# An eight-expert mixture kernel in fp32: DVE's third residual and masking, and ACT's store of the gates, put earlier in their engines' order

## The chip, the cores and the metric

The kernel runs on one core of a Trainium2 chip. The metric is device time in microseconds (us) of one execution. TensorE is called PE, VectorE DVE, ScalarE ACT, GpSimd POOL and SyncE SP.

## The reference

Four layers with residuals, over x of 128 batches x 32 steps x 128 features (4096 rows of 128), with a condition of 128 x 128. All in fp32.

```python
# layer 0: gated linear recurrence over the 32 steps
f, i = sigmoid(x @ W_f.T + b_f), sigmoid(x @ W_i.T + b_i)
f, i = f / (f + i + EPS), i / (f + i + EPS)
c = cumsum(log(f + EPS))
h = cumsum(exp(c[-1] - pad(c)[:-1]) * i * (x @ W_h.T + b_h)) + exp(c) * cond
x = x + h
# layer 1: 2 shared experts (4 chunks of 128), 8 routed experts with the top 2 gates
for k in shared:  acc += (silu(x @ s_w1[k].T) * (x @ s_w3[k].T)) @ s_w2[k].T / 2
for e in routed:  acc += (gelu(x @ r_w1[e].T) * gates[:, e]) @ r_w2[e].T
x = x + acc / 4
# layer 2: modulated linear layer
x = x + ((x * ys) @ weight) * d
# layer 3: base layer plus a rank-8 layer that depends on the batch
x = x + x @ base + (x @ x_a) @ x_b
```

## The kernel before

The activations lie transposed, features on the 128 partitions and rows along the free dimension. The 4096 rows are worked in five tiles (`TILES`) of 512, 1024, 1024, 1024 and 512 columns; the work from the first to the last chunk of a tile is called a stage, 0 to 4. In a stage t, PE runs over twelve chunks k: four of the shared experts (a product z and a second product g each) and eight routed experts (a product z each). `fill` makes these products, and `collect` adds the second matrix's product into the accumulator `acc`, three chunks later (`LAG`). ACT takes the silu or gelu of each z (L408), DVE multiplies it with g (L669) or with the expert's gates (L666, `multiply`).

Beside this the stage does the tail of the tile before: DVE scales and adds the accumulator (`second_residual`, `modulate`), PE makes the modulated product after chunk 4 (`modulated`), DVE multiplies it with d and adds x2 (`third_residual`, L705 and L708, into x3), PE makes the rank product (`rank_products`, L942, after chunk 6, in stage 4 after chunk 7), DVE masks it to each batch's own eight columns (`mask_rank`, L717, into um), PE makes the last product (`last_products`, L852 and L942, after chunk 8, in stage 4 after chunk 9), ACT copies it out (`output`, L446). It also does layer 0 and the routing of the tiles ahead, whose gates DVE computes at the end of a stage.

The gates go from DVE's table through PE (a transpose, `transpose_gates`, between chunks 1 and 2) to ACT (`store_gates`, L398, into gates_T); SP writes gates_T to HBM and reads it back spread over all partitions, one transfer for each expert (g_rows, and w_sb for the last two).

All products go through three PSUM pairs in turn. The table `USES` fixes their order; a product may start when the product three places before it in the table has been read (`take_pair` waits for `drained`). In stages 1 to 3 a part of the table reads: z1 g1 gates z2 g2 z3 g3 z4 mod z5 z6 rank z7 z8 last z9; in stage 4: z4 mod z5 z6 z7 rank z8 z9 last z10 z11; in stage 0: c1 z1 g1 gates z2 g2 z3 g3 h z4. So z3 waits for the store of the gates, h for DVE's multiply of chunk 2, stage 4's z7 for the third residual's first operation, and the last product for the masking. Each engine works off its own program in the order in which it is written, waiting for semaphores; there is no scheduler.

Of the kernel before, what the change touches and what calls it, by code (L numbers as in the profile page):

```python
# [47 lines left out]
GATES_AT, MOD_AT = 2, 4  # L48

RANK_AT = (6, 6, 6, 6, 7)  # L50
# [30 lines left out]
def build(nc, xT, w0, w1, w2, w3, cond, condT, wr, vec, rbias, outT, gates_dram):  # L81
    with ExitStack() as ctx:
# [165 lines left out]
        def wait_filled(eng, name):  # L248
            s, n = PLACE[name]
            eng.wait_ge(filled[s], n + 1)  # L250
            return pair[s], drained[s]

        def wait_drained(eng, name):
            s, n = PLACE[name]
            eng.wait_ge(drained[s], n + 1)
# [7 lines left out]
        def split_count(t, k):  # L263

            return (t - 1) * len(SPLIT) + SPLIT.index(k) + 1
# [94 lines left out]
        def _(a):  # L360
# [33 lines left out]
            def store_gates(t):  # L394
                ps, read = wait_filled(a, f"gates{t}")
                if t > 0:
                    a.wait_ge(gates_out, 16 * t)
                nc.scalar.copy(gates_T[0:routes[t].w, :], ps[0:routes[t].w, 0:P]).then_inc(read, 1)  # L398

            def activate(t, k):  # L400
                n = TILES[t][1]
                ps, read = wait_filled(a, f"z{t}.{k}")
                old = (t, k - 4) if k >= 4 else (t - 1, k + NK - 4)
                if old[0] >= 1 and old[1] in SPLIT:
                    a.wait_ge(hid_lo, split_count(*old))
                elif old[0] >= 0:
                    a.wait_ge(chunk_done, old[0] * NK + old[1] + 1)
                nc.scalar.activation(act[:, k % 4, 0:n], ps[:, 0:n], ACT.Silu if k < NS else ACT.Gelu).then_inc(read, 1)  # L408
# [56 lines left out]
            for t in range(NT):  # L465
                if t + 1 < NT:
                    a.preload_act_table_set("natural_log_exp_and_others")
                    reciprocal(t + 1)
                a.preload_act_table_set("silu_and_others")
                for k in range(NS):  # L470
                    activate(t, k)
                    if k == (2 if t == 0 else 1) and t + 1 < NT:
                        add_eps(t + 1)
                    if k == GATES_AT:
                        store_gates(t)
                a.preload_act_table_set("gelu_and_others")
                for k in range(NS, NK):
                    if t == 0 and k == 4:
                        ps, read = wait_filled(a, "h")
                        nc.scalar.activation(hT[:, :], ps[:, 0:B], ACT.Gelu,  # L480
                                             bias=vec_sb[:, V_B1:V_B1 + 1]).then_inc(read, 1)
                    activate(t, k)
                    if t > 0 and k - 1 in SPLIT:
                        round_hidden(t, k - 1)
                    if k == 6 and t + 2 < NT:
                        round_first_input(t + 2)
                    if t == 0:
                        if k == XA_AT:
                            generated("xa", XA[:, :], V_B2)
                        if k == XB_AT:  # L490
                            generated("xb", XB, V_B2 + RANK)
                        if k == XBT_AT:
                            ps, read = wait_filled(a, "xbT")
                            nc.scalar.copy(XBT[:, :], ps[:, :]).then_inc(read, 1)
                        if k in (7, 8):
                            round_w1(k - 7)
                        if k == 10:
                            a.wait_ge(wd_in, 16)
                            c = slice((SPLIT[0] - NS) * P, (SPLIT[-1] + 1 - NS) * P)
                            nc.scalar.copy(wd_hi[:, :], wd_sb[:, c]).then_inc(wd_rounded, 1)  # L500
                    if k == 8 and t + 1 < NT:
                        round_input(t + 1)
                    if k == LAST_AT[t] and t > 0:
                        output(t - 1)
                    if k == SIGMOID_AT and t + 1 < NT:
                        a.preload_act_table_set("sigmoid_and_others")
                        scores(t + 1)
                        if t + 2 < NT:
                            gates(t + 2)
                        a.preload_act_table_set("gelu_and_others")  # L510
# [6 lines left out]
        def _(v):  # L517
# [141 lines left out]
            def multiply(t, k):  # L659
                n = TILES[t][1]  # L660
                wait_drained(v, f"z{t}.{k}")
                h = act[:, k % 4, 0:n]
                if k >= NS:
                    e = k - NS
                    v.wait_ge(gates_in[e], 16 * (t + 1))
                    nc.vector.tensor_tensor(h, h, gate_rows[e][:, 0:n], ALU.mult).then_inc(gated, 1)  # L666
                    return
                ps, read = wait_filled(v, f"g{t}.{k}")
                nc.vector.scalar_tensor_tensor(out=h, in0=ps[:, 0:n], scalar=0.5, in1=h, op0=ALU.mult,  # L669
                                               op1=ALU.mult).then_inc(read, 1)  # L670
# [80 lines left out]
            for t in range(NT):  # L751
                more = t + 1 < NT
                if t > 0 and more:
                    normalise(t + 1)
                for k in range(NK):
                    multiply(t, k)
                    if t > 0 and k - 1 in SPLIT:
                        split_hidden(t, k - 1)
                    if t == 1 and k == 5:
                        v.wait_ge(wd_rounded, 1)  # L760
                        c = slice((SPLIT[0] - NS) * P, (SPLIT[-1] + 1 - NS) * P)
                        nc.vector.tensor_tensor(wd_lo[:, :], wd_sb[:, c], wd_hi[:, :].bitcast(F32),
                                                ALU.subtract).then_inc(wd_split, 1)
                    if t == 0 and k == 2:
                        v.wait_ge(w0_rounded, 1)
                        nc.vector.tensor_tensor(w0_lo[:, :], w0_sb[:, :], w0_hi[:, :].bitcast(F32),
                                                ALU.subtract).then_inc(w0_split, 1)
                    if t > 0:
                        if k == 0:
                            second_residual(t - 1)  # L770
                        if k == 1:
                            modulate(t - 1)
                        if k == MOD_AT + 1:
                            third_residual(t - 1)
                        if k == RANK_AT[t] + 1:
                            mask_rank(t - 1)
                    if t == 0:
                        if k == 0:
                            candidate(1)
                        if k == 1:  # L780
                            normalise(1)
                    if more:
                        if k == (3 if t == 0 else 1):
                            scan_initial(t + 1)
                        if k == (4 if t == 0 else 2):
                            scan_scaling(t + 1)
                        if k == (5 if t == 0 else 3):
                            add_initial(t + 1)
                        if k == (5 if t == 0 else 4):
                            weigh(t + 1)  # L790
                        if k == 6:
                            accumulate(t + 1)
                        if k == 7:
                            first_residual(t + 1)
                        if k == 8 and t + 2 < NT:
                            split_first_input(t + 2)
                        if k == 9:
                            split_input(t + 1)
                        if k == SIGMOID_AT:
                            route_first(t + 1)  # L800
                            if t + 2 < NT:
                                sum_gates(t + 2)
                            route_second(t + 1)
                        if k == SIGMOID_AT + 1 and t + 2 < NT:
                            candidate(t + 2)
                        if k == SIGMOID_AT + 2:
                            route_gates(t + 1)
                    if t == 0 and k in (9, 10):
                        split_w1(k - 9)
# [292 lines left out]
```

## Time and profile before

| what | value |
|---|---|
| median of 3 runs | 255.81 us (254.98 to 255.87) |
| profiled execution, its own time | 255.76 us |
| its span, first to last instruction | 253.8 us |
| PE busy, DVE busy, ACT busy | 94%, 78%, 57% of the span |
| stages 0, 1, 2, 3, 4 and the end begin at about | 23, 59, 115, 167, 211 and 245 us |
| mean granted TensorE clock | 0.98 |

Busy time is summed over an engine's instructions; the span is what the hardware profiler recorded between the first and the last. Time that an engine stands still is put down to the last thing it waited for. PE's end times are modelled, and its weight loads (PEld) are shown apart.

### The profile page before, as it was taken

How to read it: one execution, taken by the hardware profiler on the slowest of the kernel's cores; microseconds unless marked ns; L12 is line 12 of the kernel's file. 1: busy time of each engine (PE TensorE's matmuls, PEld its weight loads, DVE VectorE, ACT ScalarE, POOL GpSimd, SP SyncE). 2: the span in 40 equal slices, each digit the busy share in tenths (PEclk: the TensorE clock that was granted, in tenths of full speed). 3: DMA queues.
4: the chain of work that ended last, by engine and by line, in shares of the span. 5: the costliest groups of instructions: out<-in, count | busy, mean ns of one | idle time of the engine just before them, and what ended most of it. 6: DMA issues, size and time to landing. Idle time of an engine off the chain costs nothing.

```text
span 253.8 us, 2593 instructions
## 1 busy us (share of the span) xinstructions
PE 239.7 (94%) x863; PEld 152.2 (60%) x863; DVE 197.6 (78%) x293; ACT 143.8 (57%) x179; POOL 10.7 (4%) x36
## 2 busy tenths in 40 slices
PE   7839799999999999999999999999999999999885
PEld 2334256664675658886755568877556587655443
DVE  2796989679997999799979869969466689737463
ACT  2938458999453476895522668855233596433331
POOL 7700000000000000000000000000000000000000
PEclk9965999999999999999999999999999999999999
DMA  6970062000049401000494020001950020091021
GB/s 183 396 293 0 1 224 89 24 0 0 3 112 376 178 0 41 4 0 0 106 374 189 0 83 0 3 0 52 376 239 0 4 83 0 3 289 41 0 83 44
DMA packets 9164, 24.69 MB, mean 97 GB/s; under 512 B 1344, under 2 KB 2368, under 8 KB 9024
## 3 DMA queue, kind: packets, MB, share of 16 engines
q1 hardware_dynamic: 8832, 24.26, 26.5%
q10 hardware_dynamic: 288, 0.27, 0.3%
q8 instruction: 7, 0.11, 0.2%
q14 instruction: 5, 0.04, 0.1%
q0 software_dynamic: 32, 0.00, 0.0%
HBM read 22.31 MB, written 2.23 MB: 97 GB/s over the span
## 4 chain that ended last, share of the span: by engine, by line
PE 82%; DVE 12%; ACT 3%; issue 2%; DVEq 0%; ACTq 0%
PE pair L846 31%; PE acc L852 18%; PE pair L852 12%; PE acc L846 8%; PE pair L942 5%; PE pair L874 3%; PE pair L967 1%; DVE act L666 1%; PE acc L972 1%; DVE act L669 1%; DVE fp L556 1%; ACT act L408 1%; DVE h_lo L677 1%; PE pair L1052 1%; ACT L449 1%
## 5 line engine op out<-in xcount | busy, mean ns | idle before, releaser
L408 ACT ACTIVATE act<-pair 128x1024 f32<-128x1024 f32 (+1 forms) x60 | 51.7, 862 | 74.8 <-PE pair L846 69.0
L852 PE MATMUL acc<-act,wd_sb 128*128 128x512 f32 x122 | 58.5, 592 | 0.0
L666 DVE TENSOR_TENSOR act<-act,g_rows 128x1024 f32<-128x1024 f32 (+1 forms) x30 | 30.2, 1008 | 27.2 <-ACT act L408 24.9
L846 PE MATMUL pair<-xs_hi,w_hi 128*128 128x512 f32 x112 | 48.7, 504 | 0.8 <-DVE w_lo L604 0.5
L846 PE MATMUL pair<-xs_hi,w_lo 128*128 128x512 f32 x112 | 36.2, 392 | 0.0
L846 PE MATMUL pair<-xs_lo,w_hi 128*128 128x512 f32 x112 | 35.9, 390 | 0.0
L852 PEld LDWEIGHTS acc<-act,wd_sb 128*128 128x128 f32 x122 | 23.0, 189 | 17.7 <-issue 14.9
L846 PEld LDWEIGHTS pair<-xs_hi,w_hi 128*128 128x128 f32 x112 | 20.4, 189 | 18.7 <-issue 13.1
L669 DVE SCALAR_TENSOR_TENSOR act<-pair,act 128x1024 f32<-128x1024 f32 (+1 forms) x20 | 20.1, 1003 | 5.9 <-PE pair L846 3.3
L846 PEld LDWEIGHTS pair<-xs_hi,w_lo 128*128 128x128 f32 x112 | 21.0, 188 | 6.0 <-issue 1.7
L846 PEld LDWEIGHTS pair<-xs_lo,w_hi 128*128 128x128 f32 x112 | 21.0, 188 | 4.8
L677 DVE TENSOR_TENSOR h_lo<-act,h_hi 128x1024 fp32r<-128x1024 f32 (+1 forms) x20 | 21.7, 1086 | 0.1
L852 PE MATMUL pair<-X,post 128*128 128x512 f32 x32 | 17.8, 662 | 1.3 <-ACT gates_T L398 1.3
L417 ACT CAST h_hi<-act 128x1024 fp32r<-128x1024 f32 (+1 forms) x20 | 18.7, 934 | 0.5 <-PE acc L852 0.2
L852 PE MATMUL pair<-post,w_sb 128*128 128x512 f32 x28 | 13.6, 602 | 0.9 <-DVE post L717 0.9
L666 DVE TENSOR_TENSOR act<-act,w_sb 128x1024 f32<-128x1024 f32 (+1 forms) x10 | 10.1, 1007 | 4.2 <-ACT act L408 4.1
L846 PE MATMUL acc<-h_lo,wd_hi 128*128 128x512 f32 x35 | 11.4, 395 | 0.1
L846 PE MATMUL acc<-h_hi,wd_hi 128*128 128x512 f32 x35 | 11.3, 392 | 0.0
L846 PE MATMUL acc<-h_hi,wd_lo 128*128 128x512 f32 x35 | 11.2, 390 | 0.0
L852 PE MATMUL pair<-X,w_sb 128*128 128x512 f32 x18 | 9.6, 675 | 1.1 <-DMA X<-xT 1.1
L852 PEld LDWEIGHTS pair<-X,post 128*128 128x128 f32 x32 | 6.0, 208 | 6.6 <-issue 2.5
L852 PEld LDWEIGHTS pair<-post,w_sb 128*128 128x128 f32 x28 | 5.1, 189 | 7.9 <-issue 5.0
(167 smaller groups left out, 332.6 us busy)
## 6 DMA issues: line engine op xcount, KB each, us to landing
g_rows<-gates_dram SPq DMA_DIRECT2D x18, 512.0 KB, 6.5
g_rows<-gates_dram SPq DMA_DIRECT2D x12, 256.0 KB, 4.1
w_sb<-gates_dram SPq DMA_DIRECT2D x6, 512.0 KB, 9.2
X<-xT SPq DMA_DIRECT2D x3, 512.0 KB, 10.3
outT<-post SPq DMA_DIRECT2D x3, 512.0 KB, 2.6
w_sb<-w SPq DMA_DIRECT2D x1, 1088.0 KB, 9.5
post<-w SPq DMA_DIRECT2D x2, 512.0 KB, 6.0
w_sb<-gates_dram SPq DMA_DIRECT2D x4, 256.0 KB, 4.7
```

The lines of the kernel that those rows point to most:

```text
L408: nc.scalar.activation(act[:, k % 4, 0:n], ps[:, 0:n], ACT.Silu if k < NS else ACT.Gelu).then_inc(read, 1)
L417: nc.scalar.copy(h_hi[:, i, 0:n], act[:, k % 4, 0:n]).then_inc(hid_hi, 1)
L449: a.preload_act_table_set("natural_log_exp_and_others")
L556: nc.vector.tensor_tensor(l.steps(l.fp), by_batch(l.F), by_batch(l.Sum[:, 0:l.n]), ALU.mult).then_inc(f_normed, 1)
L666: nc.vector.tensor_tensor(h, h, gate_rows[e][:, 0:n], ALU.mult).then_inc(gated, 1)
L669: nc.vector.scalar_tensor_tensor(out=h, in0=ps[:, 0:n], scalar=0.5, in1=h, op0=ALU.mult, op1=ALU.mult).then_inc(read, 1)
L677: nc.vector.tensor_tensor(h_lo[:, i, 0:n], act[:, k % 4, 0:n], h_hi[:, i, 0:n].bitcast(F32), ALU.subtract).then_inc(hid_lo, 1)
L846: mm = nc.tensor.matmul(ps[:, c], w, x[:, c], start=first and w is w_hi and x is x_hi, stop=last and x is x_lo)
L852: mm = nc.tensor.matmul(ps[:, c], w, x[:, c], start=first, stop=last)
L874: mm = nc.tensor.matmul(ps[:, i * NE:(i + 1) * NE], X[:, (t0 + i) * P:(t0 + i + 1) * P], wr_sb[:, 0:NE], start=False, stop=(i == r.nt - 1))
L942: mm = nc.tensor.matmul(ps[:, c], w[:, g * P:(g + 1) * P], x[:, c], start=first, stop=last)
L967: mm = nc.tensor.matmul(ps[:, r * B:(r + 1) * B], w3_sb[:, c:c + P], hT[:, :], start=True, stop=True)
```

## The change

In `third_residual` and `mask_rank` nothing changes, but DVE runs them before the multiply of the same chunk and not after it. On ACT `store_gates` runs before the silu of chunk 2 and not after it (in stage 0, where an `add_eps` follows that silu, the store is now ahead of both). PE, SP and POOL keep their instructions and their order.

```diff
@@ ACT
                 for k in range(NS):
+                    if k == GATES_AT:
+                        store_gates(t)
                     activate(t, k)
                     if k == (2 if t == 0 else 1) and t + 1 < NT:
                         add_eps(t + 1)
-                    if k == GATES_AT:
-                        store_gates(t)
@@ DVE
                 for k in range(NK):
+                    if t > 0 and k == MOD_AT + 1:
+                        third_residual(t - 1)
+                    if t > 0 and k == RANK_AT[t] + 1:
+                        mask_rank(t - 1)
                     multiply(t, k)
                     if t > 0 and k - 1 in SPLIT:
                         split_hidden(t, k - 1)
...
                             second_residual(t - 1)
                         if k == 1:
                             modulate(t - 1)
-                        if k == MOD_AT + 1:
-                            third_residual(t - 1)
-                        if k == RANK_AT[t] + 1:
-                            mask_rank(t - 1)
```

ACT in stage 0, around the third silu (L408 silu, L398 the store of the gates, L387 the add of epsilon for the next tile):

```order
 L469 ACT_TABLE_LOAD
-L408 ACTIVATE act<-pair 128x512 x3
+L408 ACTIVATE act<-pair 128x512 x2
+L398 COPY gates_T<-pair 32x128
+L408 ACTIVATE act<-pair 128x512
 L387 ACTIVATE fp<-fp,eps_c 128x32x32
-L398 COPY gates_T<-pair 32x128
 L408 ACTIVATE act<-pair 128x512
```

The store stood behind the third silu and the add of epsilon, and now stands ahead of both.

DVE in stage 4, chunks 3 to 8 (L669 and L666 are the multiplies of a chunk, L705 and L708 the third residual, L677 the low half of a split hidden chunk, L717 the masking):

```order
 L669 SCALAR_TENSOR_TENSOR act<-pair,act 128x512 x2
-L666 TENSOR_TENSOR act<-act,g_rows 128x512 x2
+L666 TENSOR_TENSOR act<-act,g_rows 128x512
 L705 TENSOR_TENSOR post<-pair,dT 128x1024
 L708 TENSOR_TENSOR post<-post 128x1024
-L666 TENSOR_TENSOR act<-act,g_rows 128x512 x2
-L677 TENSOR_TENSOR h_lo<-act,h_hi 128x512
-L666 TENSOR_TENSOR act<-act,g_rows 128x512
+L666 TENSOR_TENSOR act<-act,g_rows 128x512 x3
 L677 TENSOR_TENSOR h_lo<-act,h_hi 128x512
 L717 TENSOR_TENSOR post<-pair,own 128x1024
+L666 TENSOR_TENSOR act<-act,g_rows 128x512
```

The third residual passes the multiply of chunk 5, and the masking passes the multiply of chunk 8 and the split of chunk 7.

DVE in stage 3, chunks 5 to 7 (L582 and L587 belong to layer 0 of the next tile; stage 2 has the same with wider tiles):

```order
 L582 TENSOR_TENSOR Cb<-Cb,Gb 128x512
-L666 TENSOR_TENSOR act<-act,g_rows 128x1024
 L705 TENSOR_TENSOR post<-pair,dT 128x1024
 L708 TENSOR_TENSOR post<-post 128x1024
-L666 TENSOR_TENSOR act<-act,g_rows 128x1024
+L666 TENSOR_TENSOR act<-act,g_rows 128x1024 x2
 L587 SCALAR_TENSOR_TENSOR Fb<-mask_H,Cb 128x512
-L666 TENSOR_TENSOR act<-act,g_rows 128x1024
-L677 TENSOR_TENSOR h_lo<-act,h_hi 128x1024
 L717 TENSOR_TENSOR post<-pair,own 128x1024
+L666 TENSOR_TENSOR act<-act,g_rows 128x1024
+L677 TENSOR_TENSOR h_lo<-act,h_hi 128x1024
```

Here the masking passes the multiply of chunk 7 and the split of chunk 6.

## Rows read from the trace of the kernel before

**Rows 1.** The page, busy us (share of the span) x instructions of each engine
```profile
PE 239.7 (94%) x863; PEld 152.2 (60%) x863; DVE 197.6 (78%) x293; ACT 143.8 (57%) x179; POOL 10.7 (4%) x36
```

**Rows 2.** The page, shares of the chain that ended last, by engine
```profile
PE 82%; DVE 12%; ACT 3%; issue 2%; DVEq 0%; ACTq 0%
```

**Rows 3.** Who waited for whom: us in total, times, longest us
```profile
ACT act L408 <- PE pair L846: 69.0, 38, 4.0
...
PE pair L852 <- ACT gates_T L398: 1.3, 1, 1.3
...
PE pair L852 <- DVE post L717: 0.9, 1, 0.9
...
PEld pair L846 <- ACT gates_T L398: 0.4, 1, 0.4
```

**Rows 4.** The chain that ended last, in order: start us, us, what
```profile
31.01 1.98 PE pair L852 x4
...
135.58 1.72 PE acc L852 x4
137.34 1.95 PE pair L942 x4
...
145.49 1.80 PE pair L852 x4
...
225.56 0.71 PE pair L846 x3
...
228.81 0.96 PE pair L846 x3
...
234.92 1.23 DVE post L717
...
236.19 1.98 PE pair L852 x4
```

**Rows 5.** Timeline, stage 0: start us, us, engine, line, operation [idle before <-releaser]
```profile
27.54 0.29 PE L931 MATMUL pair<-ident,route 128*32 128x128 f32 x1
27.67 2.01 PE L852 MATMUL pair<-X,post 128*128 128x512 f32 x4
28.73 0.60 ACT L408 ACTIVATE act<-pair 128x512 f32<-128x512 f32 x1 [1.25 <-PE pair L852]
29.66 1.15 ACT L387 ACTIVATE fp<-fp,eps_c 128x1024 f32<-128x1024 f32 x1 [0.34 <-DVE fp L556]
30.68 0.68 DVE L669 SCALAR_TENSOR_TENSOR act<-pair,act 128x512 f32<-128x512 f32 x1
30.72 0.24 ACT L398 COPY gates_T<-pair 32x128 f32<-32x128 f32 x1
```

**Rows 6.** Timeline, stage 0's middle and its hand-over to stage 1
```profile
39.33 2.31 ACT L438 ACTIVATE XA<-pair,vec_sb 128x128 f32<-128x128 f32 x8 [2.05 <-PE pair L967]
...
54.87 1.23 DVE L543 SCALAR_TENSOR_TENSOR Sb<-Fb,Gb 128x1024 f32<-128x1024 f32 x1 [1.04 <-ACT Gb L374]
```

**Rows 7.** Timeline, stage 2, modulated product to multiply of chunk 7
```profile
129.23 1.88 PE L852 MATMUL pair<-post,w_sb 128*128 128x512 f32 x4
130.19 1.22 DVE L582 TENSOR_TENSOR Cb<-Cb,Gb 128x1024 f32<-128x1024 f32 x1
133.57 1.23 DVE L666 TENSOR_TENSOR act<-act,g_rows 128x1024 f32<-128x1024 f32 x1 [2.16 <-ACT act L408]
...
141.76 1.23 DVE L666 TENSOR_TENSOR act<-act,g_rows 128x1024 f32<-128x1024 f32 x1 [1.24 <-ACT act L408]
```

**Rows 8.** Timeline, stage 4: multiplies of chunks 5 and 8, accumulation, rank product
```profile
226.92 0.69 DVE L666 TENSOR_TENSOR act<-act,g_rows 128x512 f32<-128x512 f32 x1 [1.89 <-ACT act L408]
...
227.65 1.02 PE L852 MATMUL acc<-act,wd_sb 128*128 128x512 f32 x2
...
230.47 1.88 PE L942 MATMUL pair<-post,XA 128*128 128x512 f32 x4
...
233.71 0.69 DVE L666 TENSOR_TENSOR act<-act,g_rows 128x512 f32<-128x512 f32 x1 [1.72 <-ACT act L408]
```

## Prediction, made before the change was run

> **What bounds the kernel now.** I read the page's busy table first, then the chain of waits, then the list of who waited for whom, and last the timeline at the places that those name. TensorE (PE) is busy for 239.7 of 253.8 us [rows 1], and the chain that ended last runs over PE for 82% of the span and over DVE for 12% [rows 2]. So PE is the bound, and a change elsewhere can gain only what PE stands still for. The list names two such waits at the moved operations [rows 3]: 1.3 us, once, for ACT's store of the transposed gates, and 0.9 us, once, for the masking (L717). Weight loads also waited 0.4 us for the store at a second place. ACT itself waited 69.0 us for PE in 38 waits, so a 0.25 us copy placed elsewhere on ACT has room.
>
> The third column of the chain's rows shows more than these waits. Four matmuls of a whole product take 1.72 us when nothing came before them to wait for (at 135.58) [rows 4]. After a wait the same four take 1.98 us (31.01 and 236.19) or 1.95 us (137.34): I read this as the first weights coming late after a wait; it costs about 0.25 us on top of the idle time. The same is seen for three matmuls of the split product: 0.71 us at 225.56, 0.96 us at 228.81.
>
> The Trainium skill, Perfetto Trace Analysis, section Tensor Engine Instruction, says that a matmul's end in a trace is computed from its size and not observed. By that, idle time in front of a matmul is a modelled figure; the steps between starts and the longer rows above are what I go by, and this trace agrees as far as the 1.98 against 1.72 us shows it. By the idle column alone the time would be the 253.4 us of the first rival below.
>
> **The change, part by part.**
>
> *The store on ACT, stage 0.* The gates are transposed on PE at 27.54 and done at 27.83 [rows 5]. ACT then runs the third silu at 28.73 and the add of epsilon at 29.66, the latter because it waits for DVE, and only then the store, at 30.72. The product z3 of the next chunk reuses the PSUM pair of the transposed gates, and starts at 31.01. Moved ahead of the third silu, the store runs at about 27.85 to 28.1, in the idle 1.25 us that ACT shows before that silu; the silu still starts at 28.73, since its own product is its release. PE gets to z3 at the end of the four matmuls of 27.67, at 29.68. Gain: 1.33 us of idle and 1.98 - 1.72 = 0.26 us of first weights, 1.59 us. What is late next: DVE's multiply of chunk 2 at 30.68 does not move, ends at about 31.36, and frees the pair for the small product after chunk 3 (L1012), which PE reaches six matmuls after 29.6, 1.72 + 0.86 us, at about 32.1, so there is 0.7 us left. The add of epsilon still starts at 29.66 and ends at 30.81; the silu of chunk 3, whose product ends at about 30.4, follows it.
>
> *Does stage 0's gain reach the end?* ACT stood 2.05 us waiting for PE before it unpacks XA at 39.33 [rows 6], so it follows PE when PE is earlier. DVE is the bound at the hand-over to stage 1, but the sum of the forget and input gates that opens that stretch, at 54.87, had waited 1.04 us for ACT, which waits for PE's products. So DVE is led by PE there too, and the whole 1.59 us is carried.
>
> *The store in the other stages.* In stages 1 to 3 PE shows no wait for it; the copy moves into ACT's waits for PE. It costs nothing, and were that cover gone it would cost its 0.25 us once a stage. In stage 4 weights waited 0.4 us for it [rows 3]; of that I take 0.2 us, half, because part of it is shadow of matmuls still running. Ends 0 and 0.4. SP's gate loads start earlier with the store, by about 2.9 us in stage 0 and by less later on; the buffers that they fill were released a stage before, and no output of that time is on the queue. Nobody on the chain waits for them, so I count nothing.
>
> *The third residual on DVE.* Two operations of about 1.2 us each (the masking, as wide, took 1.23 at 234.92 [rows 4]) go ahead of the multiply of chunk 5. In stage 2 the modulated product ends at 129.23 + 1.88 = 131.11, DVE's preceding operation at 130.19 + 1.22 = 131.41, and the multiply waited until 133.57 for its gelu [rows 7]. The two fit in that wait but for 0.2 us. That multiply is wanted by PE three chunks later, so 0.2 us on it are hidden. The rank product, which read x3 late, took 1.95 instead of 1.72 us at 137.34 [rows 4]; this 0.23 us goes, in stages 2 and 3: 0.46 us. In stage 1 the operations are half as wide and PE shows no wait.
>
> In stage 4 the product z7 reuses the pair that the third residual reads. The residual stood behind the multiply of chunk 5 at 226.92 [rows 8]; PE's accumulation ended at 227.65 + 1.02 = 228.67, z7 started at 228.81 and took 0.96 instead of 0.71 us. The modulated product was done at 225.56, so the residual's first half now ends at about 226.8, long before z7. Gain 0.14 + 0.25 = 0.39 us. The multiply of chunk 5 comes about 1.1 us later, at 228.0; PE wants it only after the rank product, which ends at 230.47 + 1.88 = 232.35.
>
> *The masking on DVE.* In stage 2 the last product took 1.80 instead of 1.72 us at 145.49 [rows 4]; with the same in stage 3 that is 0.16 us. In stage 4 the masking stood behind the multiply of chunk 8 (233.71, waiting for its gelu) and its split, ran at 234.92, and PE waited 0.9 us [rows 3] and took 1.98 us. The rank product ended at 232.35, so the masking of 1.23 us now ends at 233.6, before that multiply could start in any case; PE reaches the last product at 235.3. Gain 0.90 + 0.26 = 1.16 us. What follows it (ACT's copy of the output, the last two gelus, their splits) hangs on PE's end of that product one after the other and moves as a whole.
>
> *Sum:* 1.59 + 0.20 + 0.46 + 0.39 + 0.16 + 1.16 = 3.96 us. From the profiled execution's own 255.76 us this gives 251.8 us; the median of the three runs is 255.81, so the two bases agree to 0.05 us. Ends of this forecast: 0.6 us less gain if two of the small stage terms stay, 0.5 us more if the first weights cost more than the rows of four show: 251.3 to 252.4.
>
> **The rivals.**
>
> *Only the named idle goes.* If the first weights stay late because another wait takes over, just the idle times vanish: 1.33 + 0.90 + 0.14 = 2.37 us, 253.4 us. For it: only these stand in the list as waits. Against it: each new release comes 0.6 us or more before PE needs it. Chance 0.10.
>
> *Stage 0's gain is lost at the hand-over.* DVE's multiply of chunk 2 stays at 30.68, and DVE is busy to the end of the gating; if its chain holds PE in stage 1, 1.59 us are lost and the time is 253.4 us. Against it: the 1.04 us of DVE idle at 54.87. Chance 0.12.
>
> *Nothing to measure.* If a later wait for the same engines took all of it, the time stays at 255.7 us. Against it speaks that stage 4's gain lies 18 us from the end with the masking itself on the chain. Chance 0.05.
>
> *Slower: the moved operations hold DVE.* DVE runs strictly in its written order: at 141.76 it stood 1.24 us waiting for a gelu while the rank product lay finished and the masking behind could have run. After the change a product that comes late holds the ready multiply in the same way. The point that decides is whether the modulated product ends after the gelu of chunk 5, at about 133.5 in stage 2; it ends 2.4 us before. Were it later, stages 1 to 3 would lose up to 2.4 us of DVE less the 1.24 us of idle that follows, 1.16 us each, and stage 4 the full 2.4 us: 5.9 us, with only the store's 1.79 us gained, 259.9 us if all reaches PE. Chance 0.05. The Trainium skill, PSUM — Partial Sum Buffer, section Engine vs sequencer instructions, calls the queues of ScalarE and VectorE strict FIFO; by that rule such a hold would happen, and the row at 141.76 agrees that nothing overtakes.
>
> **How the numbers follow.** A measurement of this kernel can tell about 0.5% from no change, that is 254.5 and 257.1 us. The forecast has the remaining chance of 0.68. Forecast and the first two rivals are faster (0.90), the third is the same (0.05), the fourth slower (0.05). The range from 251.1 to 253.6 us takes in the forecast's ends with 0.2 us for the scatter of a median, and both rivals at 253.4; it leaves out 0.10.
>
> **What would show it.** In the profile of the changed kernel: no PE wait for L398 or L717 in the list; the store in stage 0 near 28 us; z3 near 29.6; the XA unpacking near 37.7; the sum of gates that opens the hand-over near 53.3; rank and last products of four at 1.72 us; about 249.8 us of span. Wrong would be a PE wait that is new, on a DVE multiply or on the small product after chunk 3 in stage 0, a DVE wait for the rank or modulated product longer than 0.5 us, or a stage 0 that is shorter while stage 1 is longer by as much.

## The result, and the profile after

The changed kernel takes 252.26 us (median of 6 runs, 251.57 to 253.37), the kernel before 255.94 us beside it (6 runs, 254.98 to 256.61). The ratio is 0.9865 with a 95% interval of 0.9833 to 0.9898: faster by 1.3%. The forecast was 251.8 us in a range of 251.1 to 253.6. The profiled execution took 251.57 us, with a span of 249.6 us against 253.8.

The page of the changed kernel, busy times and shares of the chain, answers to [rows 1, 2]:

```profile
PE 238.0 (95%) x863; PEld 152.8 (61%) x863; DVE 197.7 (79%) x293; ACT 143.5 (57%) x179; POOL 10.7 (4%) x36
...
PE 85%; DVE 10%; ACT 2%; issue 2%; DVEq 0%; ACTq 0%
```

DVE and ACT do the same work as before. PE's share of the chain rises from 82% to 85%, DVE's falls from 12% to 10%. PE's list of waits (us in total, times, longest) answers to [rows 3]:

```profile
PE pair L985 <- DVE act L738: 3.1, 1, 3.1
PE pair L852 <- DMA X<-xT: 1.3, 1, 1.3
PE acc L972 <- DVE Cb L518: 1.3, 1, 1.3
PE pair L874 <- DVE X L593: 1.1, 1, 1.1
PE pair L1048 <- DVE post L819: 1.1, 1, 1.1
PE pair L846 <- DVE w_lo L604: 0.5, 1, 0.5
...
```

No wait for L398 or L717 is left, on PE or on its weight loads, and none is new: these six and two of 0.3 and 0.2 us were there before. Stage 0 in the timeline, against [rows 5]:

```profile
27.55 0.28 PE L931 MATMUL pair<-ident,route 128*32 128x128 f32 x1
27.67 3.68 PE L852 MATMUL pair<-X,post 128*128 128x512 f32 x8
...
27.88 0.26 ACT L398 COPY gates_T<-pair 32x128 f32<-32x128 f32 x1 [0.44 <-PE pair L931]
...
28.74 0.60 ACT L408 ACTIVATE act<-pair 128x512 f32<-128x512 f32 x1 [0.61 <-PE pair L852]
...
30.64 0.68 DVE L669 SCALAR_TENSOR_TENSOR act<-pair,act 128x512 f32<-128x512 f32 x1
30.68 0.58 ACT L408 ACTIVATE act<-pair 128x512 f32<-128x512 f32 x1
31.19 1.02 PE L852 MATMUL acc<-act,wd_sb 128*128 128x512 f32 x2
```

The store lies in ACT's wait for the third silu's product, and the silu starts where it did, at 28.74. The four matmuls of chunk 2 and the four of chunk 3 have become one row of eight. The later engines, against [rows 6]:

```profile
37.69 2.31 ACT L438 ACTIVATE XA<-pair,vec_sb 128x128 f32<-128x128 f32 x8 [2.05 <-PE pair L967]
...
53.25 1.23 DVE L543 SCALAR_TENSOR_TENSOR Sb<-Fb,Gb 128x1024 f32<-128x1024 f32 x1 [1.06 <-ACT Gb L374]
```

Both are 1.6 us earlier, and both still wait as long as before for PE and ACT: the lead is carried through the hand-over. The chain, against [rows 4], in stages 2 and 4:

```profile
135.69 1.72 PE pair L942 x4
...
143.60 1.72 PE pair L852 x4
...
226.07 0.69 PE pair L846 x3
...
227.62 1.72 PE pair L942 x4
...
232.26 1.72 PE pair L852 x4
```

Every product that had been long after a wait has its unbroken length, and in stage 4 the chain no longer leaves PE between chunk 1 and the end of the last product. DVE there, against [rows 8]:

```profile
223.00 1.22 DVE L705 TENSOR_TENSOR post<-pair,dT 128x1024 f32<-128x1024 f32 x1 [1.25 <-PE pair L852]
...
229.44 1.23 DVE L717 TENSOR_TENSOR post<-pair,own 128x1024 f32<-128x1024 f32 x1 [0.72 <-PE pair L942]
...
230.69 0.69 DVE L666 TENSOR_TENSOR act<-act,g_rows 128x512 f32<-128x512 f32 x1
```

In stage 4 the moved operations now wait for PE's product, and the multiply of chunk 8 follows the masking without a gap. DVE's list of waits for the whole execution has both:

```profile
DVE act L666 <- ACT act L408: 25.4, 16, 4.2
...
DVE post L705 <- PE pair L852: 1.8, 2, 1.3
...
DVE post L717 <- PE pair L942: 0.7, 1, 0.7
```

One wait of DVE is gone: before, the multiply of chunk 4 in stage 4 stood 2.11 us for the gate loads.

```profile
224.34 0.69 DVE L666 TENSOR_TENSOR act<-act,g_rows 128x512 f32<-128x512 f32 x1 [2.11 <-DMA g_rows<-gates_dram]
```

The loads follow the store and are earlier with it: e1, which moves the store alone, has no such wait either. PE gained nothing by this: e2, which keeps the wait, gains as much by the third residual in stage 4 as the change does (0.41 us). That the prediction counted nothing for the loads was right.

### The profile page after: what moved, and what is told of

It reads as the page before. It is cut to its first block, busy times and chain, and to the rows that moved or that the text cites. A ratio compares the mean times of both kernels' runs of the same rounds, so it can differ in the third digit from the quotient of the medians.

```text
span 249.6 us, 2593 instructions
## 1 busy us (share of the span) xinstructions
PE 238.0 (95%) x863; PEld 152.8 (61%) x863; DVE 197.7 (79%) x293; ACT 143.5 (57%) x179; POOL 10.7 (4%) x36
## 4 chain that ended last, share of the span: by engine, by line
PE 85%; DVE 10%; ACT 2%; issue 2%; DVEq 0%; ACTq 0%
PE pair L846 32%; PE acc L852 19%; PE pair L852 12%; PE acc L846 9%; PE pair L942 5%; PE pair L874 3%; PE pair L967 1%; PE acc L972 1%; DVE act L669 1%; DVE act L666 1%; DVE h_lo L677 1%; PE pair L1052 1%; ACT L449 1%; DVE g_rows L566 1%; DVE Sb L543 0%
## 5 line engine op out<-in xcount | busy, mean ns | idle before, releaser
L408 ACT ACTIVATE act<-pair 128x1024 f32<-128x1024 f32 (+1 forms) x60 | 51.7, 861 | 71.6 <-PE pair L846 67.8
L666 DVE TENSOR_TENSOR act<-act,g_rows 128x1024 f32<-128x1024 f32 (+1 forms) x30 | 30.2, 1008 | 22.0 <-ACT act L408 21.6
L669 DVE SCALAR_TENSOR_TENSOR act<-pair,act 128x1024 f32<-128x1024 f32 (+1 forms) x20 | 20.0, 1001 | 4.4 <-PE pair L846 3.0
L677 DVE TENSOR_TENSOR h_lo<-act,h_hi 128x1024 fp32r<-128x1024 f32 (+1 forms) x20 | 21.7, 1085 | 0.0
L666 DVE TENSOR_TENSOR act<-act,w_sb 128x1024 f32<-128x1024 f32 (+1 forms) x10 | 10.1, 1007 | 3.9 <-ACT act L408 3.7
L874 PE MATMUL pair<-wr_sb,X 128*128 128x8 f32 x64 | 8.6, 268 | 1.1 <-DVE X L593 1.1
```

Of the source, the lines that this page charges most:

```text
L677: nc.vector.tensor_tensor(h_lo[:, i, 0:n], act[:, k % 4, 0:n], h_hi[:, i, 0:n].bitcast(F32), ALU.subtract).then_inc(hid_lo, 1)
L874: mm = nc.tensor.matmul(ps[:, i * NE:(i + 1) * NE], X[:, (t0 + i) * P:(t0 + i + 1) * P], wr_sb[:, 0:NE], start=False, stop=(i == r.nt - 1))
```

## The experiments

The executions differ in their first 26 us, where nothing was changed: the mean granted clock of PE between 20 and 24 us is 0.50 (the lower of its two levels) in some and up to 0.65 in others, which rise to 1.00 earlier, and from 26 us on it is 1.00 in all; the mean of a whole execution is 0.98 in some and 0.987 in others. So I measured each trace from the start of the transpose of stage 0's gates on PE (L931, timeline) to the end of PE's last matmul (the chain's last row of PE):

| kernel | from, to | distance | against before |
|---|---|---|---|
| before | 27.54, 251.34 | 223.80 | |
| the change | 27.55, 247.14 | 219.59 | -4.21 |
| e1, store only | 27.81, 249.71 | 221.90 | -1.90 |
| e2, third residual only | 28.21, 250.95 | 222.74 | -1.06 |
| e3, masking only | 27.98, 250.39 | 222.41 | -1.39 |
| e4, store behind the silu | 27.91, 247.89 | 219.98 | -3.82 |
| e5, both one chunk earlier | 27.75, 247.55 | 219.80 | -4.00 |
| e6, halves of w1 earlier | 27.95, 245.98 | 218.03 | -5.77 |
| e7, e6 and output later | 28.00, 245.96 | 217.96 | -5.84 |

Up to 0.1 us of a difference between two distances is not the edit's: from the transpose to the small product L1012 the five runs with the store where the change has it take 4.46 to 4.56 us, and the three with the store where it was 6.05 to 6.15 us.

**e1: only the store.** DVE as before, ACT as in the change.

```diff
                 for k in range(NS):
+                    if k == GATES_AT:
+                        store_gates(t)
                     activate(t, k)
...
-                    if k == GATES_AT:
-                        store_gates(t)
```

> Only ACT's store of the gates is moved; DVE is as before. Theory (each part takes away the PE waits at its own places, and these add up): z3 of stage 0 about 1.6 us earlier, z3 of stage 4 about 0.25 us earlier, nothing else; span 253.8 - 1.85 = 251.95 us. Rival (the gain of stage 0 is lost where DVE leads, at the hand-over to stage 1, and the whole change's gain is DVE's): the lead of stage 0 is gone after 70 us and the span is 253.5 us or more.

Measured: 254.16 us, ratio 0.9913 (0.9882 to 0.9945); the distance is 1.90 us shorter. Rows of its chain (the logits of tile 1, the rank product of stage 2, and the masking of stage 4, which still stands on the chain behind the multiply):

```profile
47.50 0.17 PE pair L870 x2
...
136.04 1.96 PE pair L942 x4
...
233.30 1.23 DVE post L717
```

In the chain of the kernel before, the logits are here:

```profile
48.83 0.17 PE pair L870 x2
```

The logits come 19.69 us after the transpose, against 48.83 - 27.54 = 21.29 before: 1.60 us of lead, and it is still there at the rank product of stage 2 (136.04 - 27.81 against 137.34 - 27.54, 1.57 us). The rival falls: DVE leads at the hand-over, but is led there by PE's products.

**e2: only the third residual.**

```diff
                 for k in range(NK):
+                    if t > 0 and k == MOD_AT + 1:
+                        third_residual(t - 1)
                     multiply(t, k)
...
-                        if k == MOD_AT + 1:
-                            third_residual(t - 1)
```

> Only the third residual is moved. Theory: the rank products of stages 2 and 3 take 1.72 instead of 1.95 us, 0.27 us each with the gap before them, and z7 of stage 4 is 0.4 us earlier; span 253.8 - 0.95 = 252.85 us. Rival (what the earlier residual gives, the masking that still stands behind the multiply takes back): the wait of 0.9 us for L717 grows by 0.4 us and the span is 253.3 us.

Measured: 255.22 us, ratio 0.9954 (0.9924 to 0.9984); the distance is 1.06 us shorter. Of this 0.10 us lies between the transpose and the small product L1012 (6.05 us, before 6.15), where nothing of this edit acts; 0.96 us is the residual's (0.27 us at each of the rank products of stages 2 and 3, 0.41 us in stage 4). PE's list keeps one wait for the masking, no longer than it was:

```profile
PE pair L852 <- DVE post L717: 0.9, 1, 0.9
```

So the rival falls here too: the masking's wait moves with the rest.

**e3: only the masking.**

```diff
                 for k in range(NK):
+                    if t > 0 and k == RANK_AT[t] + 1:
+                        mask_rank(t - 1)
                     multiply(t, k)
...
-                        if k == RANK_AT[t] + 1:
-                            mask_rank(t - 1)
```

> Only the masking is moved. Theory: the last products of stages 2 and 3 gain 0.1 us each, that of stage 4 about 1.2 us; z7 of stage 4 still waits for the third residual; span 253.8 - 1.4 = 252.4 us. Rival (the masking is early only because the residual is): PE keeps a wait for L717 of 0.4 us or more and the span is 253.2 us.

Measured: 254.84 us, ratio 0.9939 (0.9917 to 0.996); the distance is 1.39 us shorter, 0.09 of it ahead of L1012 again, 1.30 us for the masking. PE's wait for L717 is gone. Its chain shows the two products that still pay for the late residual:

```profile
137.70 1.95 PE pair L942 x4
...
190.04 1.96 PE pair L942 x4
```

The three parts make 1.90 + 0.96 + 1.30 = 4.16 us, the whole change 4.21: they add up within 0.05 us, and none lives on another.

**e4: the store behind the third silu, ahead of the add of epsilon only.** As the change but for ACT:

```diff
-                    if k == GATES_AT:
-                        store_gates(t)
                     activate(t, k)
+                    if k == GATES_AT:
+                        store_gates(t)
                     if k == (2 if t == 0 else 1) and t + 1 < NT:
                         add_eps(t + 1)
```

> As the change, but the store stands behind the third silu and only ahead of the add of epsilon (in stages 1 to 4 so it is where it was before). Theory (after a wait the first weights come late, even where the idle column shows nothing): the store ends at about 29.6 us, z3 of stage 0 starts within 0.1 us of the end of the matmuls before it and still loses 0.3 to 0.5 us against the change; with 0.25 us in stage 4 the span is 249.6 + 0.65 = 250.25 us. Rival (only idle time counts): the span is 249.6 + 0.25 = 249.85 us.

Measured: 252.29 us, ratio 0.9848 (0.9805 to 0.9891), not to be told from the change by time; the distance is 0.39 us longer than the change's. In stage 0, from the transpose to L1012, it is 32.56 - 27.91 = 4.65 against 32.05 - 27.55 = 4.50 us: 0.15 us. The other 0.24 us are stage 4's, where the store is as late as before. Stage 0 in its timeline:

```profile
28.04 3.83 PE L852 MATMUL pair<-X,post 128*128 128x512 f32 x8
...
29.59 0.24 ACT L398 COPY gates_T<-pair 32x128 f32<-32x128 f32 x1
...
29.89 0.30 PEld L852 LDWEIGHTS pair<-X,post 128*128 128x128 f32 x2 [0.75 <-ACT gates_T L398]
```

The eight matmuls are one row, so the idle column shows nothing, but they take 3.83 us, against 3.68 in the change. A window that opens later shows the last four of them, z3 and its g, as a row of their own:

```profile
29.89 1.98 PE L852 MATMUL pair<-X,post 128*128 128x512 f32 x4
31.71 1.02 PE L852 MATMUL acc<-act,wd_sb 128*128 128x512 f32 x2
```

The row has the 1.98 us that it had behind the wait, and the next starts 1.82 us after it; in the change it is 1.88 us (at 29.48), and 31.19 - 29.48 = 1.71 us. So something is lost under an empty idle column, as the theory said, but 0.15 us against the change, and 0.09 to 0.19 us against the five runs named above, where the theory said 0.3 to 0.5. Two things follow. Nearly all of stage 0's wait came from the add of epsilon in front of the store, not from the silu; and the 0.26 us that I had put down to late weights are not all that (below).

**e5: both moved one chunk further forward**, where the product is not there yet.

```diff
-                    if t > 0 and k == MOD_AT + 1:
+                    if t > 0 and k == MOD_AT:
                         third_residual(t - 1)
-                    if t > 0 and k == RANK_AT[t] + 1:
+                    if t > 0 and k == RANK_AT[t]:
                         mask_rank(t - 1)
                     multiply(t, k)
```

> As the change, but the third residual goes ahead of the multiply of chunk 4 and the masking ahead of the multiply of chunk 6 (chunk 7 in stage 4), where the product that it reads is not there yet and ready work stands behind it. Theory (DVE may be held for a few us without PE noticing, since what stands behind is wanted three chunks later): DVE waits 2 us and more for PE at L705 and L717 in stages 2 and 3, and still the span is 249.6 to 250.1 us. Rival (a hold at the head of DVE's queue passes on to PE, as in the slower case of the prediction): 1 us or more is lost in each of stages 1 to 4, span 253.5 us or more.

Measured: 251.58 us, ratio 0.9816 (0.9781 to 0.985), by time no slower than the change; the distance is 0.21 us longer than the change's. DVE's waits in the list:

```profile
DVE post L705 <- PE pair L852: 11.8, 4, 4.6
DVE act L666 <- ACT act L408: 9.8, 5, 3.4
DVE post L717 <- PE pair L942: 8.4, 4, 2.6
```

In stage 2 the gelu of chunk 4 starts at 126.34 and ends at 127.36, and DVE stands until 129.77 with the multiply of chunk 4 ready behind the residual:

```profile
126.34 1.02 ACT L408 ACTIVATE act<-pair 128x1024 f32<-128x1024 f32 x1 [2.14 <-PE pair L846]
...
129.77 1.22 DVE L705 TENSOR_TENSOR post<-pair,dT 128x1024 f32<-128x1024 f32 x1 [2.02 <-PE pair L852]
```

DVE is held for 20.2 us in all at the head of its queue and PE loses 0.21 us. Of these 0.21 us, 0.05 lies ahead of L1012, where the edit does nothing; most of the rest is lost in stage 4, just ahead of the last product, where the accumulation that reads a split made behind the masking takes 0.86 us in the chain (0.69 in the change's):

```profile
231.81 0.86 PE acc L846 x3
```

The slower case of the prediction was not only unlikely: even where its condition holds, its price is not paid in stages 1 to 3. DVE waited nearly as long without the hold: its waits at L666, L705 and L717 are 25.4 + 1.8 + 0.7 = 27.9 us in the change and 9.8 + 11.8 + 8.4 = 30.0 us here. So the hold takes the place of waits for gelus, and the chunk that is held is collected only three chunks later.

**e6: the low halves of w1 earlier on DVE.** With the change in place, PE's remaining wait in the middle of the kernel is the 0.5 us for L604, at the start of stage 1.

```diff
                         if k == 8 and t + 2 < NT:
                             split_first_input(t + 2)
+                        if t == 0 and k == 8:
+                            split_w1(0)
...
                             route_first(t + 1)
+                            if t == 0:
+                                split_w1(1)
                             if t + 2 < NT:
                                 sum_gates(t + 2)
...
-                    if t == 0 and k in (9, 10):
-                        split_w1(k - 9)
```

> As the change, and the two low halves of w1 (L604) are made earlier on DVE, in its waits: the first behind chunk 8's low half of the next input, the second ahead of the gates' sum of stage 2's tile. Theory (from 54 to 68 us DVE leads and PE follows): DVE's two 1.2 us operations leave that stretch, PE's wait of 0.5 us for L604 and its late first weights behind DVE go, 1.2 to 1.8 us, span 247.8 to 248.4 us. Rival (PE's products lead there as well): less than 0.4 us, span 249.2 us or more.

Measured: 250.27 us, ratio 0.9757 (0.9729 to 0.9786), below the change's interval: this version beats both kernels. The distance is 1.56 us shorter than the change's; its span is 248.5 us, with the transpose 0.40 us later than in the change. PE's list has no wait for L604's result any more. The two operations in its timeline:

```profile
47.85 1.22 DVE L604 TENSOR_TENSOR w_lo<-post,w_hi 128x1024 fp32r<-128x1024 f32 x1
49.30 0.69 DVE L666 TENSOR_TENSOR act<-act,g_rows 128x512 f32<-128x512 f32 x1 [0.23 <-ACT act L408]
...
52.58 1.23 DVE L604 TENSOR_TENSOR w_lo<-post,w_hi 128x1024 fp32r<-128x1024 f32 x1
53.73 1.22 DVE L543 SCALAR_TENSOR_TENSOR Sb<-Fb,Gb 128x1024 f32<-128x1024 f32 x1
```

Both lie where DVE had been waiting, for a gelu and for the gates, and the sum of the gates starts as long after the transpose as before (25.78 us, the change 25.70). So DVE did lead from 54 us on (PE and ACT lead it up to the sum of the gates, as e1 shows), and shortening it there reached the end.

**e7: e6, and the copy of the output behind the last gelus.**

```diff
-                    if k == LAST_AT[t] and t > 0:
+                    if k == (LAST_AT[t] if t < END else NK - 1) and t > 0:
                         output(t - 1)
```

> As e6_w1_halves, and in stage 4 ACT copies the last product of the tile before out behind the gelus of chunks 10 and 11, not ahead of them. Theory: the chain of gelu, multiply and halves of the last two chunks hangs on that copy of 1.0 us; about 0.4 us less than e6_w1_halves. Rival: the products themselves come just as late, no change against e6_w1_halves.

Measured: 250.25 us, ratio 0.976 (0.973 to 0.9791), no different from e6. The gelu of chunk 10 starts 0.20 us earlier, but that of chunk 11 does not:

```profile
235.28 0.60 ACT L408 ACTIVATE act<-pair 128x512 f32<-128x512 f32 x1 [3.72 <-PE pair L848]
...
236.67 0.60 ACT L408 ACTIVATE act<-pair 128x512 f32<-128x512 f32 x1 [0.28 <-PE pair L848]
```

In e6:

```profile
235.48 0.60 ACT L408 ACTIVATE act<-pair 128x512 f32<-128x512 f32 x1
...
236.65 0.60 ACT L408 ACTIVATE act<-pair 128x512 f32<-128x512 f32 x1
```

In e7 the gelu of chunk 11 waits 0.28 us for its own product, which PE makes behind the last one, and starts where it did in e6. I had read the copy as the link of that chain; all but 0.2 us of it filled a wait for PE. The distance is 0.07 us shorter, not 0.4: the rival was right.

## Why the prediction was right

The lead of the changed kernel, read off from the rows before and after, place by place:

| term | forecast | measured | from |
|---|---|---|---|
| store, stage 0 | 1.59 | 1.62 | gates' sum: 54.87 - 53.25 |
| third residual, stages 2 and 3 | 0.46 | 0.54 | ends of the rank products against the ends of the accumulations ahead of them |
| masking, stages 2 and 3 | 0.16 | 0.18 | ends of the last products |
| store, stage 4 | 0.20 | 0.26 | accumulation after chunk 3 |
| third residual, stage 4 | 0.39 | 0.41 | 230.63 - 227.62 = 3.01 in all by then |
| masking, stage 4 | 1.16 | 1.18 | 236.19 + 1.98 - 232.26 - 1.72 = 4.19 in all by then |

**The sum** was 3.96 us and the span shows 4.2. The measured terms add up to 4.19 us, and no term is off by more than 0.08 us. That is the third residual's in stages 2 and 3, where the prediction left out the gap ahead of each rank product: in stage 2 the accumulation ends at 135.58 + 1.72 = 137.30, and the product starts at 137.34 [rows 4]. The median of the runs, 252.26, lies 0.46 us above the forecast, and the profiled execution 0.23 below it: the six runs spread over 1.8 us, which is more than the error of the sum. By the medians of runs side by side the gain is 255.94 - 252.26 = 3.68 us, so the sum lies between the two measures; that it is right to 0.3 us is as much as can be said.

**What hides what** was right as put. The silu did not move, the multiply of chunk 2 did not move and was early enough for the small product behind chunk 3, the store in stages 1 to 3 cost nothing, and the hand-over carried the whole lead (e1 shows it alone).

**The rivals.** "Only the named idle goes" would have given 253.4 us, "lost at the hand-over" the same; e1 refutes the second, and the chain's rows of 1.72 us the first, with a distance that is 4.21 us shorter where that rival has 2.37. "Nothing to measure" falls by the interval, which ends at 0.9898. The slower case was brought about in e5 and cost 0.21 us instead of the 5.9 us that I had priced: the step that failed in it was to let a hold on DVE, less 1.24 us of idle, count in full for PE. The order of the cases did not hang on it.

**One sign was set wrong.** The prediction called a DVE wait of more than 0.5 us for the rank or the modulated product a sign of being wrong. There are three such waits: 0.55 us (stage 3) and 1.25 us (stage 4) for the modulated product, 0.72 us (stage 4) for the rank product. PE lost nothing by them; they stand where DVE had waited for a gelu before (1.89 and 1.72 us in stage 4 [rows 8]). A wait on an engine that is not the bound was no sign of loss; a new wait of PE would have been one, and there is none.

**One reading behind a right number was wrong.** I took the 1.98 against 1.72 us as first weights that come late. In the timeline of the kernel before, four such matmuls have 1.88 us where unbroken, and the next row of this kind starts 1.72 us after their start (127.51, and 129.23 [rows 7]); after the wait the next starts at 32.83, 1.82 us later:

```profile
31.01 1.98 PE L852 MATMUL pair<-X,post 128*128 128x512 f32 x4 [1.33 <-ACT gates_T L398]
32.83 1.02 PE L852 MATMUL acc<-act,wd_sb 128*128 128x512 f32 x2
...
127.51 1.88 PE L852 MATMUL acc<-act,wd_sb 128*128 128x512 f32 x4
```

So 0.10 us is lost after the wait, and 0.16 us is the tail of the last matmul, which the next one covers when there is no wait. The idle column counts from that modelled end, so it leaves out the same 0.16 us, and adding the chain's surplus gave the right sum. This is the step that e4's expectation rested on, and there it failed: 0.09 to 0.19 us where 0.3 to 0.5 were expected.

## What to carry to other kernels

When an engine runs in written order, put an operation that reads a finished product, and whose result frees a buffer or feeds the bound engine, ahead of one that waits for something later: here 4.2 us came from twelve DVE operations (three in each of four stages) and five copies in another place, with no instruction more or less. Price it from the waits of the bound engine at that place and the length of the rows behind them, and ask what is late next. A hold on an engine that is not the bound costs only what its readers have not in hand.

## What I had not expected

PE's idle time is understated by about 0.16 us where one 512-column fp32 product waits behind another, because a row's end is modelled to lie past the start of an unbroken successor (127.51 + 1.88 = 129.39, past 129.23); a wait shorter than that shows no idle at all (e4: none shown, 0.09 to 0.19 us lost). And DVE could be held for 20.2 us in eight places (e5) at a cost of 0.21 us at most, though it is busy for 79% of the span: most of that hold took the place of other waits.
